# Softmax denominators: from a matmul with ones per block to sums on GpSimd and one matmul

**Profiler page.** The page is one execution under the profiler, slowest core; times in us unless marked ns, Lnnn a source line. Parts: engine busy times, 40 slices in busy tenths (PEclk is TensorE's granted clock), DMA queues, the critical chain, the costliest instruction groups (busy, mean ns, idle before and its releaser), DMA issues.

```text
span 835.5 us, 29925 instructions
## 1 busy us (share of the span) xinstructions
PE 746.0 (89%) x12640; PEld 635.9 (76%) x12640; DVE 502.3 (60%) x1105; ACT 541.8 (65%) x944; POOL 458.5 (55%) x778
## 2 busy tenths in 40 slices
PE   1476889999999999999999999999999999898865
PEld 1355768888888878788888888788888888687753
DVE  4345665766577475767666575757666675654432
ACT  2145668677777676777677676776777775846432
POOL 4247565856656473856566464747566563735120
PEclk9777999999999999999999999999999999999997
DMA  4001000001010101010010101010010001010000
GB/s 138 13 1 27 11 19 16 14 14 29 8 34 4 40 2 40 3 28 16 11 32 7 37 2 40 3 40 3 13 29 9 22 5 26 3 28 3 14 13 13
DMA packets 55620, 16.86 MB, mean 20 GB/s; under 512 B 37696, under 2 KB 54976, under 8 KB 55488
## 3 DMA queue, kind: packets, MB, share of 16 engines
q1 hardware_dynamic: 55488, 14.95, 7.7%
HBM read 6.54 MB, written 4.19 MB: 13 GB/s over the span
## 4 chain that ended last, share of the span: by engine, by line
PE 73%; DVE 13%; ACT 7%; POOL 3%; issue 3%; DMA 0%; POOLq 0%; SPq 0%; DVEq 0%; ACTq 0%
PE bo L629 13%; PE D L559 10%; PE D L490 8%; PE bx L615 8%; PE D L650 7%; PE bx L587 6%; PE D L492 6%; PE D L491 5%; DVE nm L750 4%; DVE rden L756 3%; PE D L545 3%; DVE th L707 3%; PE bx L526 2%; ACT L479 2%; PE bx L610 2%
## 5 line engine op out<-in xcount | busy, mean ns | idle before, releaser
L750 DVE TENSOR_REDUCE nm<-bx 128x8 f32<-128x512 f32 (+4 forms) x160 | 145.4, 960 | 18.2 <-PE bx L587 12.0
L462 ACT ACTIVATE pT<-bx 128x1872 f32<-128x1872 f32 x64 | 111.6, 1743 | 55.6 <-PE bx L532 34.7
L629 PE MATMUL bo<-pT,vblk 128*32 128x156 f32 (+4 forms) x2048 | 98.6, 270 | 0.0
L559 PEld LDWEIGHTS D<-wdown,act 128*128 128x128 f32 x768 | 90.9, 195 | 9.2 <-DVE act L714 5.4
L559 PE MATMUL D<-wdown,act 128*128 128x128 f32 x768 | 94.3, 280 | 3.9 <-DVE act L714 3.9
L714 DVE TENSOR_TENSOR act<-th,D 128x512 f32<-128x512 f32 x96 | 65.4, 683 | 46.1 <-PE D L492 45.8
L629 PE MATMUL bo<-pT,fconst 128*32 128x156 f32 (+4 forms) x2048 | 93.0, 265 | 0.0
L707 DVE SCALAR_TENSOR_TENSOR th<-th,D 128x512 f32<-128x512 f32 x96 | 63.1, 680 | 48.7 <-ACT th L445 47.8
L445 ACT ACTIVATE th<-D 128x512 f32<-128x512 f32 x96 | 56.9, 595 | 44.7 <-PE D L492 42.8
L587 PE MATMUL bx<-kT,qblk 32*128 32x156 f32 (+3 forms) x2048 | 79.0, 292 | 3.6 <-DVE nm L750 3.6
L545 PE MATMUL D<-ident,xn 128*128 128x128 f32 x256 | 42.7, 293 | 36.1 <-ACT xn L418 34.7
(11 more groups left out here) (134 smaller groups left out, 1765.0 us busy)
## 6 DMA issues: line engine op xcount, KB each, us to landing
x_in<-in_x SPq DMA_DIRECT2D x16, 256.0 KB, 3.4
vblk<-vn SPq DMA_DIRECT2D x256, 16.0 KB, 1.8
out_y<-x SPq DMA_DIRECT2D x16, 256.0 KB, 3.7
w<-in_w SPq DMA_DIRECT2D x2, 256.0 KB, 5.6
bconst<-in_bconst SPq DMA_DIRECT2D x1, 414.0 KB, 4.4
fconst<-in_fconst SPq DMA_DIRECT2D x1, 276.0 KB, 4.2
gate_i<-in_w_gate SPq DMA_DIRECT2D x1, 192.0 KB, 2.5
up_i<-in_w_up SPq DMA_DIRECT2D x1, 192.0 KB, 2.5
```

What stands on the lines that cost most here:

```text
L462: sc.activation(pT[w][:, :, at:at + wide], bxv[:, :, 0:wide], ACT.Exp, scale=HD ** -0.5).then_inc(exp_done.sem, 1)
L559: mm = pe.matmul(to[:, t * D:(t + 1) * D], act[SIDE[w]][:, n, t * P:(t + 1) * P], wdown[:, n], start=(n == 0), stop=(n == CH - 1))
L629: mm = pe.matmul(bo[rows_of(g), half * T + b * BLK:half * T + b * BLK + n], still, pT[w][:, g, at:at + n], start=(b == 0 and half == 0), s ...
L750: ins = ve.tensor_reduce(nm[w][:, run[0]:run[-1] + 1].rearrange("p b g -> p g b"), bxv[:, :, at:at + wide * len(run)].rearrange("p g (b c) ...
```

**Starting point.**

| what | value |
|---|---|
| median of 3 runs | 837.11 us (836.51 to 837.73) |
| profiled execution | 837.31 us, span 835.5 us |
| TensorE matmul busy | 746.0 us, 89% of the span |
| VectorE / ScalarE / GpSimd busy | 502.3 / 541.8 / 458.5 us (60 / 65 / 55%) |
| mean granted clock of TensorE | 0.973 of full speed |
| chain that ended last | TensorE 73%, VectorE 13%, ScalarE 7%, GpSimd 3% |

**Computes.**

```python
x = x + 0.5 * ffn(layernorm(x))            # silu(x wg) * (x wu), times wd; integer weights / 127
x = x + block(layernorm(x))
x = x + 0.5 * ffn(layernorm(x))

def block(u):
    h = layernorm(u) * norm1_w + norm1_b   # layernorm of what is already normalised
    Q, K, V = ...                          # 16 heads of 8 features; rope on Q and K
    scores = Q K^T / sqrt(8) + mask        # a query sees itself and the 124 tokens before it
    attn_out = softmax(scores) V
    u = u + (attn_out wo^T) * ls1
    f = gelu(layernorm2(u) w1^T + b1) w2^T + b2
    return u + f * ls2
```

**Patch.** The products with ones over single blocks go. GpSimd adds the exponentials of all blocks of a half into a new tile `psum` (four groups of 256 queries), in twelve pieces, four after the first `exp` and eight after the second; the products with ones are then four matmuls of 256 columns per half. `u` (the normalised input of the block) is computed by ScalarE instead of GpSimd. The low parts for the two outer feed-forward parts are made by VectorE, straight from PSUM, so that ScalarE's full copy there goes; VectorE also makes the small terms of variance and mean that GpSimd had made, and the double layernorm is folded into one scale. The lists of parts and the PSUM banks are arranged anew. The lists and `BANK` are cut below.

```diff
+SUMS = (((0, 32, (0,), False, 0), (32, 124, (0, 1), False, 0), (156, 32, (1, 2), False, 0), (64, 92, (2,), True, 2)),
+        ((188, 32, (2, 3), False, 0), (96, 92, (3,), True, 4), (220, 32, (3, 4), False, 0), (252, 4, (4, 5), False, 0),
+         (128, 92, (4,), True, 6), (160, 92, (5,), True, 9), (192, 64, (6,), True, 10), (224, 32, (7,), True, 11)))
 POOL_ORDER = (
-    (5, "lo", "ffn2"), (3, "nm", 1), (4, "rs", "gelu"), (4, "ux"), (2, "add", 0), (2, "add", 1), (1, "rs", "attn"),
-    (4, "lo", "gelu"), (0, "rs", "ffn1"), (2, "nm", 0), (0, "lo", "ffn1"), (4, "rs", "ffn2"), (1, "lo", "attn"), (2, "uu"),
+    (5, "rs", "ffn2"), (0, "rs", "ffn1"), (3, "xb"), (3, "acc", 0, 0), (2, "add", 0), (4, "ux"), (2, "add", 1),
+    (4, "rs", "gelu"), (3, "acc", 0, 1), (3, "acc", 1, 0), (1, "rs", "attn"), (4, "lo", "gelu"), (3, "acc", 1, 1),
+    (2, "nm", 0), (1, "lo", "attn"), (2, "us"), (2, "nm", 1),
 )
...
+                elif name == "us":
+                    pool.wait_ge(lnv_done["attn"].sem, lnv_done["attn"].of(i))
+                    pool.wait_ge(u_done.sem, u_done.of(i - 2))
+                    pool.tensor_tensor(rstd_u[par][:], lnv["attn"][par][:, 2], mhalf[:], ALU.pow).then_inc(rs_u_done.sem, 1)
+                    pool.wait_ge(rs_u_done.sem, rs_u_done.of(i, 1))
+                    pool.tensor_tensor(shift_u[par][:], lnv["attn"][par][:, 1], rstd_u[par][:], ALU.mult).then_inc(rs_u_done.sem, 1)
+                elif name == "xb":
...
-                    for n in range(NT):
-                        pool.tensor_tensor(x1b[par][:, n], x1[par][:, n], b2l[:], ALU.add)
-                    for n in range(NT):
-                        ins = pool.tensor_scalar(u[par][:, n], x1[par][:, n], mv["attn"][par][:, n, 0:1],
-                                                 rstd_u[par][:, n:n + 1], ALU.subtract, ALU.mult)
-                    ins.then_inc(u_done.sem, 1)
+                    pool.tensor_tensor(x1b[par][:], x1[par][:], b2l[:].unsqueeze(1).to_broadcast([P, NT, D]), ALU.add)\
+                        .then_inc(xb_done.sem, 1)
...
+                elif name == "acc":
+                    done = w * sum(ADDS)
+                    pool.wait_ge(pv_done.sem, pv_done.of(i - 1, w + 1))
+                    pool.wait_ge(exp_done.sem, exp_done.of(i, 2 * w + c + 1))
+                    for first, wide, blocks, more, after in SUMS[c]:
+                        to = psum[w][:, :, first:first + wide]
+                        p = [pT[w][:, :, MAIN_AT[b] + first - BLK * b:MAIN_AT[b] + first - BLK * b + wide] for b in blocks]
+                        if more:
+                            pool.wait_ge(acc_done.sem, acc_done.of(i, done + after))
+                            pool.tensor_tensor(to, to, p[0], ALU.add).then_inc(acc_done.sem, 1)
+                        elif len(p) == 2:
+                            pool.tensor_tensor(to, p[0], p[1], ALU.add).then_inc(acc_done.sem, 1)
+                        else:
+                            pool.tensor_copy(to, p[0]).then_inc(acc_done.sem, 1)
...
+                elif name == "u":
+                    sc.wait_ge(ux_done.sem, ux_done.of(i - 2))
+                    sc.wait_ge(rs_u_done.sem, rs_u_done.of(i))
+                    sc.wait_ge(x1_done.sem, x1_done.of(i))
+                    for t in range(NT):
+                        ins = sc.activation(u[par][:, t], x1[par][:, t], ACT.Identity, bias=shift_u[par][:, t:t + 1],
+                                            scale=rstd_u[par][:, t:t + 1])
+                    ins.then_inc(u_done.sem, 1)
...
-                        for half in range(2):
-                            for g in range(G):
-                                still = ones_blk if half else vblk[par][:, w * NB + b].rearrange("p j (d g) -> p g (j d)", g=G)[:, g]
-                                mm = pe.matmul(bo[rows_of(g), half * T + b * BLK:half * T + b * BLK + n], still,
-                                               pT[w][:, g, at:at + n], start=(b == 0 and half == 0), stop=(b == NB - 1),
-                                               skip_group_check=True)
+                        for g in range(G):
+                            pe.matmul(bo[rows_of(g), b * BLK:b * BLK + n],
+                                      vblk[par][:, w * NB + b].rearrange("p j (d g) -> p g (j d)", g=G)[:, g],
+                                      pT[w][:, g, at:at + n], start=(b == 0), stop=(b == NB - 1), skip_group_check=True)
+                    pe.wait_ge(acc_done.sem, acc_done.of(i, (w + 1) * sum(ADDS)))
+                    for g in range(G):
+                        mm = pe.matmul(bo[rows_of(g), T:2 * T], ones_blk, psum[w][:, g], start=False, stop=True,
+                                       skip_group_check=True)
                     mm.then_inc(pv_done.sem, 1)
...
+                    mean, var = mv[w][par][:, :, 0], mv[w][par][:, :, 1]
+                    ve.tensor_scalar(lnv[w][par][:, 1], mean, -1.0, None, ALU.mult)
+                    if w == "attn":
+                        ve.tensor_scalar(lnv[w][par][:, 2], var, EPS, None, ALU.add)
+                    ve.tensor_scalar(lnv[w][par][:, 0], var, EPS_TWICE if w == "attn" else EPS, None, ALU.add)\
+                        .then_inc(lnv_done[w].sem, 1)
...
+                elif name == "lo":
+                    ve.wait_ge(ht_done[w].sem, ht_done[w].of(i))
+                    ve.tensor_tensor(hT[w][1][:], bd[BANK["lnT", w]][:], hT[w][0][:].bitcast(F32), ALU.subtract)\
+                        .then_inc(lo_done[w].sem, 1)
```

More of the change, by code:

```diff
@@ L20 @@
 EPS = 1e-5
+EPS_TWICE = EPS * EPS / (1 + EPS)
+TWICE = float(np.float32((1 + EPS) ** -0.5))
 SCALE = float(np.float32(1.0 / 127.0))
@@ L62 @@
 HALVES_SWAPPED = [row // HD * HD + (row + HD // 2) % HD for row in range(BLK)]
+SUMS = (((0, 32, (0,), False, 0), (32, 124, (0, 1), False, 0), (156, 32, (1, 2), False, 0), (64, 92, (2,), True, 2)),
+        ((188, 32, (2, 3), False, 0), (96, 92, (3,), True, 4), (220, 32, (3, 4), False, 0), (252, 4, (4, 5), False, 0),
+         (128, 92, (4,), True, 6), (160, 92, (5,), True, 9), (192, 64, (6,), True, 10), (224, 32, (7,), True, 11)))
+ADDS = tuple(len(unit) for unit in SUMS)
 PE_ORDER = (
-    (3, "max", 1, 0), (4, "pv", 1), (1, "gate", "ffn1", 0), (1, "gate", "ffn1", 1), (3, "nmT", 0), (3, "max", 1, 1),
[5 rows of a table removed]
@@ L72 @@
-    (1, "lnT", "attn"), (3, "main", 1, 1), (4, "w2"), (0, "lnT", "ffn1"),
+    (2, "max", 0, 0), (5, "up", "ffn2", 2), (1, "down", "ffn1"), (2, "v"), (4, "lnT", "gelu"), (2, "max", 0, 1),
+    (3, "pv", 0), (2, "max", 1, 0), (5, "down", "ffn2"), (4, "w1", 0), (4, "w1", 1), (4, "w1", 2), (4, "w1", 3),
+    (1, "lnT", "attn"), (2, "max", 1, 1), (4, "w2"), (2, "nmT", 0), (1, "qk", 0), (0, "lnT", "ffn1"), (2, "main", 0, 0),
[4 rows of a table added]
 )
 VE_ORDER = (
[3 rows of a table removed]
-    (2, "rot", 1), (5, "sg", "ffn2", 2), (1, "res", "ffn1"), (1, "stat", "attn"), (5, "mul", "ffn2", 2),
@@ L79 @@
-    (0, "stat", "ffn1"), (2, "mx", 0, 0), (5, "res", "ffn2"), (2, "mx", 0, 1), (3, "norm", 0), (4, "x2"),
[6 rows of a table added]
 )
 SC_ORDER = (
[L82 to L85, removed]
@@ L86 @@
-    (3, "lnh", "gelu"), (0, "lnx", "attn"), (3, "gelu", 0), (3, "gelu", 1), (3, "gelu", 2),
+    (4, "gelu", 3), (1, "lnh", "attn"), (0, "lnx", "ffn1"), (2, "blkk", 1), (2, "nmx", 0), (0, "lnh", "ffn1"),
+    (2, "exp", 0, 0), (4, "lnx", "ffn2"), (2, "nmx", 1), (2, "exp", 0, 1), (4, "lnh", "ffn2"), (0, "tanh", "ffn1", 0),
+    (0, "tanh", "ffn1", 1), (2, "exp", 1, 0), (1, "blkq", 0), (4, "tanh", "ffn2", 0), (0, "tanh", "ffn1", 2),
+    (4, "tanh", "ffn2", 1), (2, "exp", 1, 1), (3, "lnx", "gelu"), (4, "tanh", "ffn2", 2), (2, "u"), (1, "blkk", 0),
@@ L87 @@
+    (1, "blkq", 1), (3, "lnh", "gelu"), (1, "vx"), (0, "lnx", "attn"), (3, "gelu", 0), (3, "gelu", 1), (3, "gelu", 2),
 )
 POOL_ORDER = (
-    (5, "lo", "ffn2"), (3, "nm", 1), (4, "rs", "gelu"), (4, "ux"), (2, "add", 0), (2, "add", 1), (1, "rs", "attn"),
-    (4, "lo", "gelu"), (0, "rs", "ffn1"), (2, "nm", 0), (0, "lo", "ffn1"), (4, "rs", "ffn2"), (1, "lo", "attn"), (2, "uu"),
+    (5, "rs", "ffn2"), (0, "rs", "ffn1"), (3, "xb"), (3, "acc", 0, 0), (2, "add", 0), (4, "ux"), (2, "add", 1),
+    (4, "rs", "gelu"), (3, "acc", 0, 1), (3, "acc", 1, 0), (1, "rs", "attn"), (4, "lo", "gelu"), (3, "acc", 1, 1),
@@ L91 @@
+    (2, "nm", 0), (1, "lo", "attn"), (2, "us"), (2, "nm", 1),
 )
 SP_ORDER = (
-    (3, "vdma"), (0, "load"), (6, "store"),
+    (0, "load"), (6, "store"), (3, "vdma"),
 )
 BANK = {
[8 rows of a table removed]
[8 rows of a table added]
 }
@@ L167, in build @@
         cols = sb("cols", [P, 4 + CF])
+        norm1 = sb("norm1", [P, 1])
         rows = sb("rows", [P, 3, D])
@@ L170, in build @@
         mhalf = sb("mhalf", [P, NT])
-        minus_one = sb("minus_one", [P, NT])
         wgate = two("wgate", [P, HID], F32R)
@@ L184, in build @@
         mv = {b: two(f"mv_{b}", [P, NT, 2]) for b in LN}
-        lnv = {b: sb(f"lnv_{b}", [P, 4, NT]) for b in LN}
```

(63 more changed lines are left out.)

**Forecast.** The prediction took TensorE to bound the steady part: 2.6 us less per pair takes the period from 46.5 to 43.9 us and the time to 796 us; a little for GpSimd's queue makes 800 us, range 780 to 826 us.

**Outcome.** Change in run time: -5.2%.

The kernel after takes 793.82 us (791.35 to 794.15, four runs) against 837.23 us for the kernel before: a ratio of 0.948 (95% interval 0.946 to 0.950), faster by 43 us. The profiled execution took 793.78 us, with a span of 791.7 us.

What follows compares the result with a forecast made beforehand.

Steps and rivals of the forecast that it cites:

- The first step: In the steady part TensorE bounds the kernel: busy 292.3 of 300 us, ahead of GpSimd, VectorE and ScalarE.
- The second step: TensorE's product part of 3.49 us: ones lose about 1.75 us, their replacement costs 0.47 us, net 1.3 us per half.
- The third step: TensorE's saving of 2.6 us per pair, 41 us in all, lies on the path, since TensorE waits for almost nothing.
- the few microseconds added for GpSimd's queue: A little added to 796 us because long sums can precede maxima and turned q and k in GpSimd's in-order queue.
- The fourth step: GpSimd: sums some 8 us per half, about 36 us per period near 44, full but not the bound.
- The way in which it could have ended slower: GpSimd sums delay a turned k or maximum by 5 us per pair: period 49 us, 876 us; chance of slower 0.11.

**Why the prediction was right.**

The prediction was 800 us, 780 to 826 us, faster; the kernel takes 793.8 us, against 837.2 before. The main cause is the one that it named: TensorE has 2.4 us less work per pair, and it is the engine that sets the period. The run that shows it keeps the new orders and the moves and puts the products with ones back per block, without the sums: 825.9 us, with a period of 46.42 us against 44.00. So the products are 34 us of the 43, four percent of the time before.

The first step, that TensorE bounds the steady part, holds on both sides: it was busy 97.4% of a 300 us stretch before and 98.5% after.

The second step priced the product part from its duration in the chain, not from its groups' busy times. A product part of 3.49 us was to lose half and gain 0.47 us, net 1.3 us. It measured 1.82 us for V and 0.43 us for the four products with ones, net 1.24. The groups' busy times on the page would have misled: the products with ones were listed with 93.0 us of busy time and those with V with 98.6 us, but both run side by side, and putting four products in place of the ones per block freed 2.43 us per pair, 39 us in sixteen, not 93.

The third step was that all 41 us lie on the path. That was too much: the products gave 34 us, since the pairs that fill and drain the pipeline aren't bound by TensorE throughout. Between the profiled executions with and without the old products ten steady periods differ by 23.3 us, nearly ten times 2.43. But the stretch up to the third pair differs by 2.5 us and the one behind the thirteenth by 4.4 us, where three pairs each would have given 7.3. The prediction missed in the other direction by leaving out what the rest of the change does there: with the products put back, the new orders, `u` on ScalarE and the low parts and statistics on VectorE were still 10 us faster than the kernel before, at an unchanged period. The two errors nearly cancel, so that the number came out this close is in part luck; the few microseconds added for GpSimd's queue were not needed. Where some of the 10 us comes from can be read at the start of the run. The chain that ended last, for the first pair's second layernorm, before and after (start, duration, instructions):

```profile
33.84 0.20 POOL minus_mean_attn L339
34.04 0.20 POOL lnv_attn L340
34.31 1.05 POOL rstd_u L349
35.43 0.21 POOL lnv_attn L351
35.71 0.21 POOL lnv_attn L353
36.00 0.24 POOL lnv_attn L355
36.31 1.05 POOL rstd_attn L357
37.43 0.20 POOL lnr L359
37.71 0.20 POOL shift_attn L361
```

```profile
30.66 0.39 DVE mv_attn L717 x4
31.59 1.02 POOL rstd_attn L352
...
38.84 0.77 PE D L507
```

Before, nine small operations one after the other took 4.1 us; after, one power on GpSimd stands in the chain behind VectorE's small terms. From the end of the statistics to the start of ScalarE's scaling it is 4.2 us before and 1.9 us after. The order of the parts counts for more here. From the start of that scaling to the first projection of q and k (the last line above; at 49.12 us in the kernel before) it is 11.2 us before and 5.9 us after: in the kernel before ScalarE scales and copies the next pair's tokens before it copies the transposed tokens of the first pair. In the steady part such chains are hidden: between 200 and 500 us TensorE waits for no layernorm in either kernel. How the 10 us divide between this, the low parts and the orders was not tried.

The fourth step was that GpSimd would be full but not the bound, at about 36 us per period of 44, with sums of 8 us per half. It measured 35.1 us and 8.1 us. VectorE gained 2.5 us per period and ScalarE 0.1, where two and one had been forecast; both stayed behind TensorE. With the sums left out altogether, and the four products with ones reading a constant, the time was 791.3 us, no different within the intervals: the sums cost at most some 3 us.

The way in which it could have ended slower, sums ahead of what TensorE needs in GpSimd's in-order queue, at 876 us, was real. It came out in runs that undo the making of room: the sums alone in the kernel before, in its old order, took 904.8 us, and the kernel after with `u` and both low parts back on GpSimd 893.4 us. What waited was in the main not a turned k or a maximum, as the prediction put it, but the denominators (35.7 us of TensorE's waits in the first of these runs), the low parts, and a residual sum that waits for `u` (48.2 us of TensorE's waits in the second). The low parts alone on GpSimd, in the one place tried, cost about 18 us ((0.970 - 0.948) x 837), and `u` alone, placed early, no more than a few microseconds. So moving the low parts to VectorE was worth these 18 us against the one place on GpSimd that was tried; that `u` had to move was not shown.

**What to carry to other kernels.**

Price a group that runs side by side with another by the chain's duration of the whole part, not by its busy time. Work moved from the bounding engine to one with idle time is free only if nothing urgent stands behind it: with the low parts on GpSimd and 84% of it busy the kernel lost 2%, with `u` there and 87% busy hardly anything, and the difference was whose operand waited in the queue. Count a steady gain over the periods that the engine really bounds, and look at filling and draining by themselves: there dependent chains and the order of the parts count more, and the engine's load less.

**What the hardware showed unexpectedly.**

In the run with `u` and both low parts on GpSimd a pause of TensorE cost more than its length. TensorE waited 3.61 us for VectorE's residual sum before a transposition, and then (TensorE's timeline: start, duration, group):

```profile
387.26 1.11 PE L562 MATMUL D<-ident,xn 128*128 128x128 f32 x4 [3.61 <-DVE x L748]
...
390.33 3.11 PE L644 MATMUL bo<-pT,vblk 128*32 128x156 f32 x64
```

The windows of that run, 6 us each (behind the engines' busy times: granted clock, DMA share, GB/s):

```profile
379.00:385.00 6.00, 4.65 (x43) 4.21 (x35) 3.03 (x5) 3.12 (x8) 5.84 (x10) 1.00 0.01 1
385.00:391.00 6.00, 3.74 (x44) 2.88 (x48) 2.81 (x13) 2.51 (x5) 3.35 (x5) 0.59 0.16 46
391.00:397.00 6.00, 6.00 (x127) 4.96 (x120) 5.09 (x6) 1.04 (x3) 5.76 (x10) 0.84 0.01 3
```

Behind the pause the granted clock averaged 0.59 of full speed, mostly its lower level of 1.2 GHz, and the 64 instructions with V took 3.04 us in the chain instead of 1.82. The Trainium skill, "TensorE: Matmul & The Clock Gate", section "What's actually happening", has two levels, half and full rate; the trace agrees as far as a mean of 0.59 can show it. In the kernel after the clock stayed at 1.00 from 200 to 500 us. Over the whole of this run the same 10,848 matmul instructions kept TensorE busy 747.9 us, against 715.8 us in the kernel after.

VectorE's small term of the negated mean for the third layernorm (`lnv_gelu`, 128x4) took 502 ns in the mean in the kernel after, and 170 ns with GpSimd's sums left out; one of those began at 417.59 us, in an idle time of GpSimd. In the kernel after one began at 420.19 us, while GpSimd added the halves of the turned k (419.49 to 420.77 us), and lasted 0.60 us, to the end of that sum. The Trainium skill, "SBUF — State Buffer", section "Who interferes with whom", says that such a `tensor_scalar` can take the port pair that VectorE shares with GpSimd, and that the loser is blocked rather than slowed; this pair of times agrees. Here it isn't shown to have cost time: GpSimd waited 6.8 us in all for the small terms of this layernorm, beside TensorE's work.
